# GpSimd's row scatters mixed with goal copies and spread out, goals read six slots ahead, and seven more slots a stage with rows transposed by the load

**Profile.** One profiled execution on the slowest core, in us unless ns is written; L12 is line 12 of the kernel. 1 busy time (PEld: TensorE's weight loads), 2 busy tenths in 40 slices (PEclk: granted clock), 3 DMA queues, 4 the chain that ended last, 5 costly groups with the idle time before them and its releaser, 6 DMA issues.

```text
span 863.9 us, 22245 instructions
## 1 busy us (share of the span) xinstructions
PE 660.8 (76%) x5316; PEld 383.9 (44%) x5316; DVE 645.7 (75%) x2163; ACT 489.3 (57%) x999; POOL 368.2 (43%) x517
## 2 busy tenths in 40 slices
PE   2212799899999717777888988887798989999910
PEld 2211466556666503223343344243565656666600
DVE  5899588768887664788788668846598867777757
ACT  2537377767777524257646545543367877777600
POOL 2676547855555504201201123341735864455510
PEclk9999999999999957889999999897899999999965
DMA  9966946865646263722220233452933654444168
GB/s 292 359 214 225 369 165 210 272 202 153 166 109 152 60 206 109 231 70 89 77 56 21 61 105 123 149 164 101 375 108 117 218 161 122 111 110 110 42 194 292
DMA packets 120914, 139.73 MB, mean 162 GB/s; under 512 B 46236, under 2 KB 102549, under 8 KB 120664
## 3 DMA queue, kind: packets, MB, share of 16 engines
q1 hardware_dynamic: 107064, 103.67, 39.4%
q0 software_dynamic: 13728, 34.64, 11.4%
HBM read 72.64 MB, written 63.46 MB: 158 GB/s over the span
## 4 chain that ended last, share of the span: by engine, by line
PE 47%; DVE 19%; issue 12%; DMA 7%; ACT 6%; POOL 4%; SPq 2%; POOLq 1%; DVEq 0%; ACTq 0%
PE banks L647 15%; PE banks L667 8%; PE banks L1703 3%; ACT w2s L1904 3%; PE banks L1679 3%; PE banks L1745 3%; PE banks L656 3%; PE banks L1633 2%; POOL x_rows L498 2%; PE banks L1656 2%; DVE X L1156 2%; DVE pbh L2063 2%; DMA arena<-y_rows 2%; PE banks L578 1%; POOL y_rows L526 1%
## 5 line engine op out<-in xcount | busy, mean ns | idle before, releaser
L526 POOL DMA_INDIRECT y_rows<-y,goal x158 | 164.5, 1041 | 161.4 <-DVE y L1120 60.8
L647 PE MATMUL banks<-w1s,rT 128*128 x684 | 170.5, 386 | 1.1 <-DVE w2s L896 1.1
L1904 ACT ACTIVATE w2s<-banks 128x1024 f32<-128x1024 f32 (+3 forms) x128 | 89.9, 702 | 97.0 <-PE banks L1687 95.1
L2063 DVE CUSTOM_DVE_ANT_0 pbh<-banks,maskq 128x128 bf16<-128x128 f32 (+3 forms) x256 | 113.2, 487 | 42.1 <-PE banks L1656 34.7
L667 PE MATMUL banks<-w2s,hsT 128*128 x948 | 129.8, 273 | 10.0 <-DVE hsT L1113 9.5
L1091 DVE TENSOR_SCALAR pbh<-banks 128x256 f32<-128x256 f32 x158 | 67.0, 424 | 80.4 <-ACT pbh L759 72.9
L784 ACT ACTIVATE banks<-arena 128x512 f32 x142 | 85.4, 601 | 44.0 <-DVE pbh L1091 37.2
L498 POOL DMA_INDIRECT x_rows<-row,row_to x80 | 85.8, 1073 | 42.3 <-DVE row_to L989 22.4
L667 PEld LDWEIGHTS banks<-w2s,hsT 128*128 128x128 f16 x948 | 83.8, 97 | 34.3 <-issue 22.4
L647 PEld LDWEIGHTS banks<-w1s,rT 128*128 128x128 f16 x684 | 63.6, 99 | 59.9 <-issue 6.3
L759 ACT ACTIVATE pbh<-banks 128x256 f32<-128x256 f32 x158 | 60.1, 381 | 38.0 <-PE banks L647 36.4
(11 more groups left out here) (292 smaller groups left out, 1154.1 us busy)
## 6 DMA issues: line engine op xcount, KB each, us to landing
row<-x_rows SPq DMA_DIRECT2D x81, 136.0 KB
arena<-in_w SPq DMA_DIRECT2D x16, 512.0 KB, 6.8
w1s<-y_rows SPq DMA_DIRECT2D x16, 512.0 KB, 4.9
arena<-y_rows SPq DMA_DIRECT2D x16, 512.0 KB, 8.0
arena<-b_rows SPq DMA_DIRECT2D x10, 768.0 KB, 8.0
qk_split<-w1s SPq DMA_DIRECT2D x48, 128.0 KB
arena<-qk_split SPq DMA_DIRECT2D x64, 96.0 KB, 2.3
w_lent<-w1s SPq DMA_DIRECT2D x10, 512.0 KB
```

The lines of the kernel that those rows point to most:

```text
L526: pool.indirect_dma_start(y_rows[m], bass.IndirectOffsetOnAxis(ap=goal[:, n % NG, :], axis=0), y[:, n % NY, :], None, bounds_check=K * T - ...
L647: mm = pe.matmul(o, left[:, 2 * r + k, :], w1s[:, bass.ds(e, 1), k, w, :], start=False, stop=(k == HC - 1 and w == 1), skip_group_check=True)
L1904: act.activation(probs[j][:, 2 * pl:2 * pl + 2, :], banks[:, 2:4, 0:SEQ - j * P], ACT.Exp, scale=0.25).then_inc(s("exp"), 1)
L2063: dve.tensor_tensor_reduce(junk[:, (n * U + j) % 3, 0:W], query_bank[(n * U + j) % 3][:, 0:W], maskq[:, SEQ - W:], 1.0, -3e38, ALU.add, AL ...
```

**Timings so far.**

| | before |
|---|---|
| median time of 3 runs, us | 870.42 (869.14 to 871.51) |
| time of the profiled execution, us | 865.67 |
| its span, us | 863.9 |
| TensorE busy (share of the span) | 660.8 us (76%) |
| VectorE | 645.7 us (75%) |
| ScalarE | 489.3 us (57%) |
| GpSimd | 368.2 us (43%) |
| mean granted TensorE clock | 0.934 |
| chain that ended last: TensorE, VectorE, issue, DMA, GpSimd | 47%, 19%, 12%, 7%, 4% |

**Task.**

```python
x = L0_attn_x
x = x + 0.5 * _L0_ffn_ref(_layernorm(x), norm_w, gate_w, gate_b, w1, b1, w2, b2)
x = x + _L0_attn_ref(_layernorm(x), Wqkv, bqkv, Wo, bo)          # 16 heads, causal, ALiBi
x = x + 0.5 * _L0_ffn_ref(_layernorm(x), norm_w, gate_w, gate_b, w1, b1, w2, b2)

def _L0_ffn_ref(x, ...):                                          # E = 16 experts, top 4
    t = xf * rsqrt(mean(xf * xf) + EPS) * norm_w
    vals, idx = top_k(t @ gate_w.T + gate_b, 4)
    G = zeros.at[rows, idx].set(softmax(vals))
    h = einsum('mh,eoh->emo', t, w1) + b1
    a = minimum(h[..., ::2], LIMIT); b = clip(h[..., 1::2], -LIMIT, LIMIT)
    act = a * sigmoid(1.702 * a) * (b + 1.0)
    y = einsum('emi,edi->emd', act, w2) + b2
    return x + einsum('me,emd->md', G, y)
```

**Change tried.** Ten row tiles (first stage) or eight (second stage) are scattered ahead of the first goal copy, and the other scatters of the first three batches stand between the copies of goals 0 to 4. Goals are then copied six slots ahead instead of five, except that slots from 33 on are not read until slot 29. The 16 scatters of the last batch, one in each slot of 9 to 24 before, stand in four slots of five from slot 8 to 26. Slots 9, 13, 17, 21, 25, 29 and 33 of each stage have their rows transposed by the load.

```diff
         BY_PRODUCT = 8
+        AHEAD = 6
...
-            AHEAD = 5
...
-            scatter_at = [9 + j for j in range(TPB * K)]
+            scatter_at = [8 + j + j // 4 for j in range(TPB * K)]
...
             def by_load(n):
-                return n % SLOTS >= AHEAD_OF_LAST + 2 and n % 2 == 1
+                return n % 2 == 1 if n % SLOTS >= AHEAD_OF_LAST + 2 else n % SLOTS >= 9 and n % SLOTS % 4 == 1
...
                 if m == 0:
-                    for i in range(LAST_ROUTED * TPB - 1):
+                    for i in range(LAST_ROUTED * TPB - 2):
                         scatter(i)
-                for n in range(FIRST, FIRST + AHEAD):
-                    goals_of(n)
-                if m == 0:
-                    scatter(LAST_ROUTED * TPB - 1)
+                    between = [[], [(10, (0, 1))], [(10, (2, 3))], [(11, (0, 1))], [(11, (2, 3))]]
+                else:
+                    between = [[], [(8, range(K))], [(9, range(K))], [(10, range(K))], [(11, range(K))]]
+                for t in range(5):
+                    goals_of(FIRST + t)
+                    for i, choices in between[t]:
+                        scatter(i, choices)
+                read = FIRST + 5
                 for n in range(FIRST, LAST):
                     t = n - FIRST
-                    if n + AHEAD < LAST:
-                        goals_of(n + AHEAD)
+                    if t + AHEAD < AHEAD_OF_LAST or t >= AHEAD_OF_LAST - 4:
+                        while read <= min(n + AHEAD, LAST - 1):
+                            goals_of(read)
+                            read += 1
                     if t in scatter_at:
...
-                for i in range(LAST_ROUTED * TPB):
+                for i in range((LAST_ROUTED - 1) * TPB):
                     scatter(i)
```

**Effect.** New time over old: 1.0286, so slower.

The changed kernel takes 896.6 us (median of 4 runs, 894.1 to 897.8) against 871.0 us (4 runs): the ratio is 1.0286, 95% interval 1.0248 to 1.0325. It is 25.6 us slower. The two profiled executions took 896.68 and 865.67 us, 31.0 us apart, because that one of before was a short one.

A forecast was written before the change was run, and what follows sets the result against it. The prediction took GpSimd to bound slots 9 to 24, TensorE after the change. From 871.0 us, 3 (first start) + 8.6 (both stages) - 3.5 (late scatter, transposing loads) = 8 us less: 862.5 us, from 855 to 869.5.

The forecast's parts named there:

- The bound that wasn't: Slots 9 to 24: GpSimd's 2.63 us turn bounds; spreading scatters makes TensorE the bound, 4.3 us a stage up to slot 33.
- The last scatter two slots later: Slot 33 waits for it, then pads and its load; 3 to 4 us lost, together with the transposing loads' holds.
- The loads by transpose: Each saves TensorE 0.39 us of transposes; holding buffers and delaying queued loads shares the 3 to 4 us loss.
- The second stage's start: The second stage starts on other waits than the first and gains nothing there from earlier goal copies.
- the 3 us that the sum counted: First stage's start: the first goal copy comes about 5 us earlier, and TensorE gains some 3 us once.
- the prediction's way to the other side: Transposing loads come late in busy DMA, about 1 us at each of 14, slot 33 too: near 874 us; slower 0.10.

**Why the prediction was wrong.**

The prediction was 862.5 us, from 855 to 869.5; the time is 896.6. The main cause is that the row loads became late. Each of the three places where time was lost ends with TensorE waiting for a row load, and the chain that leads to that load had little or no room before the change: SyncE's queue had 2.26 us of work a slot against a pace of 2.45, and TensorE already waited for slot 33 (3.2 us in the second stage). Three parts of the change made it longer: the later last scatter, the extra loads by transpose, and the second stage's scatters put behind the goal copies. With all three undone, and the rest of the change kept, the kernel took 868.6 us, a ratio of 0.9972 to the kernel before, where the changed kernel has 1.0286.

**The bound that wasn't.** This step failed first. The prediction read GpSimd as the bound of slots 9 to 24, since it turned over in 2.63 us and TensorE needs 2.51 for a slot, and took 4.3 us a stage from spreading the scatters and transposing by load. Slots 8 to 20 then took 33.7 and 35.2 us, against 34.1 and 35.0: no gain. The trace of before had it, in two ways.

First, the slots did not follow each other at 2.51 us there. The 16 slots from 9 to 24 took 45.0 and 44.8 us before, 2.8 us each. The last batch is routed there beside the slots: one slot took 5.3 and 6.2 us, as ScalarE did that batch's exponentials in it with two table loads of 1.28 us each, and TensorE waited for ScalarE. A turn of 2.63 us is shorter than that, and GpSimd waited for y. Its waits in the kernel before, 125 to 186 us:

```profile
POOL y_rows L526 <- ACT y L773: 6.4, 3, 4.1
POOL y_rows L526 <- DVE y L1120: 3.1, 2, 1.6
```

Second, TensorE did not wait for GpSimd. What it waited for in 640 to 705 us of the kernel before, which hold the second stage's slots 8 to 31:

```profile
PE banks L667 <- DVE hsT L1113: 1.9, 4, 0.7
PE banks L578 <- ACT rT L752: 1.7, 1, 1.7
```

No wait goes back to GpSimd or to a stored y. Only where the slots came faster, 2.54 and 2.40 us each from slot 18 to 24, could GpSimd fall behind; the four y buffers held that, and it made it up when the scatters were over. Its timeline before:

```profile
701.01 1.20 POOL L526 DMA_INDIRECT y_rows<-y,goal  x1 [0.30 <-DMA y_rows<-y,goal]
...
702.56 0.99 POOL L526 DMA_INDIRECT y_rows<-y,goal  x1 [0.16 <-issue]
...
703.95 0.98 POOL L526 DMA_INDIRECT y_rows<-y,goal  x1 [0.16 <-issue]
```

Those are 1.4 to 1.6 us from one y to the next, beside 2.63 while it scattered. Even by the prediction's own numbers GpSimd would be only 16 x 0.12 = 2 us late after 16 slots, less than one slot, and there are four buffers. Only the last scatter counted, because slot 33 waits for it.

**The last scatter two slots later.** The prediction named this and put it, together with the transposing loads, at 3 to 4 us in all. That term was mis-sized: the later scatter costs some 12 us. With the scatters back in slots 9 to 24 alone the kernel took 885.5 us, a ratio of 1.0141 to the kernel before in place of 1.0286, and slots 31 to 35 took 5.1 and 7.8 us less. The terms are two slots at 2.4 us a stage, and then what was overlooked: the wait was already there (3.22 us in the second stage before), so every microsecond of lateness counts in full; and TensorE, idle for 7.4 us, restarts at a granted clock of 0.50, 1.2 GHz, with a down product of 1.49 us instead of 0.82, where the 3.2 us wait of before was followed by a clock of 1.00. That clock step agrees with the Trainium skill, page "TensorE: Matmul & The Clock Gate", Part 1: the throttled state is the default, and activity releases it. How the 12 us divide between these terms was not measured.

**The loads by transpose.** The prediction credited each with 0.39 us of TensorE and feared late DMA data. The 14 extra loads cost some 12 us: with them alone taken out the kernel took 886.5 us, a ratio of 1.0152 (the intervals leave 5 to 19 us). The mechanism was named only in passing ("the loads behind it in the queue wait with it") and not priced. From slot 18 to 32 SyncE's queue has a pad write and a load a slot, 2.26 us of its time against the 2.45 us that a slot took in the second stage before, and a transposing load makes that about 4 us (3.76 to 4.23). Four slots then took the queue 11.3 and 11.2 us, and TensorE wants them in 3 x 2.51 + 2.12 = 9.7. Slots 20 to 31 went from 30.7 and 26.9 us to 35.7 and 31.4. Two runs bear it out. Three more table reads on the queue in slots 21, 25, 29 and 33, with no extra transposing load at all, put on top of the kernel with all three parts undone, took it from a ratio of 0.9972 to 1.0089 and slots 20 to 31 from 29.4 and 27.2 to 33.7 and 30.4 us; and transposing loads in slots 9, 13 and 17 alone, where there are no pads, showed no cost beyond the intervals (0.9993, interval 0.9973 to 1.0013). That a smaller part of the loss comes from the buffer, which a transposing load gets only after the product four slots back, is not excluded. The 0.39 us of TensorE that each should save didn't show in whole times either.

**The second stage's start.** The prediction said that the change "gains nothing there", and so put this term at nothing; it lost. GpSimd now copies two goals before it scatters tile 8, that copy waits for slot 0's load, and the loads of slots 4 to 7 wait for the scatters. Slots 0 to 8 took 27.5 us instead of 22.0. With this part alone undone they took 24.2 us and the kernel 887.8, a ratio of 1.0190 in place of 1.0286; some 3 us of the 8 are shown at the stage's start, and 4 come from a place that the edit doesn't touch.

**What held.** Goals came 5 us earlier at the first stage's start and slot 3 was 4 us earlier, as forecast; but of the 3 us that the sum counted, 1.8 us were left at slot 8, as slot 6's load took 11.2 us to land and TensorE waited 1.8 us for it. Also right was the name of the danger: the prediction's way to the other side had transposing loads come late and slot 33 with them, but it gave that 874 us, not 896.6, and laid it to a busy DMA stretch and not to the queue.

**What to carry to other kernels.**

Before an engine is called the bound of a stretch, measure the pace of that very stretch and ask what the paced engine waited for: a slot's own work on TensorE (2.51 us) was less than the 2.8 us that the slots took. And an engine whose turn is longer than the pace isn't the bound as long as its buffers hold the lag and nothing waits for its last piece. Price a DMA on the queue that issues it, not only in bytes and landing time; where each slot already nearly fills a queue, one longer issue in four makes the queue the bound. And work that a later phase waits for, like the last batch's scatters, should be done early and not evenly spread.

**What the runs showed of the hardware.**

The stretch from slot 78 of the first stage to slot 0 of the second varied from 324.1 to 330.6 us over the eight profiled kernels, in no order that follows the edits.
